# Retention stage: the scaling of q is issued one block earlier, and the loop over two halves of heads is split in two

## The chip, the cores and the metric

The kernel runs on all 8 cores of one Trainium2 chip. Each core takes 2048 of 16384 tokens and runs the same program without talking to the others. The metric is the device time of the slowest core, in microseconds.

## The reference

One transformer layer on `x` of shape (1, 16384, 1024), float32: retention (16 heads, key size 64, value size 128, chunks of 64 tokens), then a mixture of 8 experts of which each token uses two. The lines that matter here:

```python
q, k = _rope(q, k)
q = q * DK ** (-0.5)
dq = gamma[:, None] ** (i + 1.0)
def step(S, inp):
    qi, ki, vi = inp
    o_inter = jnp.einsum('bhcd,bhde->bhce', qi * dq[None, :, :, None], S)
    A = jnp.einsum('bhid,bhjd->bhij', qi, ki) * Dmat[None]
    o_intra = jnp.einsum('bhij,bhje->bhie', A, vi)
    S = gC[None, :, None, None] * S + jnp.einsum('bhjd,bhje->bhde', ki * dkv[None, :, :, None], vi)
    return (S, o_inter + o_intra)
...
rms = o * jax.lax.rsqrt(jnp.mean(o * o, axis=-1, keepdims=True) + 1e-05) * g_norm_w
o = rms * (g * jax.nn.sigmoid(g))
return o.reshape(b, t, H * DV) @ Wo
```

## The kernel before

A small recorder (class KB) takes every operation with the buffers that it reads and writes. It appends the operation to its engine's stream in the order of the Python code and puts a semaphore wait in front of it where another engine's operation has to be done first. So each engine runs its operations strictly in the order in which the code emits them; a later one never passes a waiting one. DMAs of this stage are issued by SP (SyncE), with the same rule.

The program has three stages with barriers between them. The prefix stage computes layer norm and projections for the core's own tokens and for the tokens ahead of them, whose k and v give the starting state `Sf`; it stores q, k, v and g of the own tokens in memory. The retention stage (`_retention`) follows, then the experts (`_ffn`), which start by loading their first weights.

`_retention` walks over 16 blocks of 128 tokens (`tau`). At the top of a block, `tau_loads(tau + 1)` issues three loads through SP: q and k of the next block into one of two buffers each (`qtk`, shown as r_q, and `ktk`, r_k), and x into the accumulator `accS`. Then:

- VectorE multiplies q of this block by `dq128`, in place (L971).
- TensorE transposes k (L976) and q (L986) into `pTr`; ScalarE copies them (L992, L998) to `kTs` and `LT`; TensorE transposes q once more (L981) and ScalarE copies it (L1001).
- Two chunks of 64 tokens follow (`ci`). Each loads k, v and g through SP (g into the single buffer `grc`, r_g). ScalarE applies Silu to g (L1009) and copies the state into the lower rows of `RT` (L1011). VectorE then decays the state (L1016), scales k (L1021), and multiplies the scores, which TensorE has made in pA (L1025), by the mask (L1031).
- Within a chunk, a loop over two halves of 8 heads (`hh`). TensorE writes the output of 8 heads into the upper 64 rows of `pO` (L1038). ScalarE copies it to `osb` (L1045) and squares it into `osq` (L1048). TensorE writes the k-v products of these heads into the other 64 rows of `pO` (L1053), and VectorE adds them to the state (L1060). Then VectorE sums the squares (L1065), ScalarE takes the root (L1069), VectorE takes the reciprocal (L1072) and multiplies by it (L1077) and by the gate (L1079). TensorE transposes the result (L1084), and ScalarE copies it to `o3T` (L1094). Both halves use the same `pO`.
- At the end of the block TensorE multiplies by Wo (L1103, 32 matmuls) and VectorE adds the product to `accS` (L1109). In blocks 1 to 4 a router for the block before follows (`p2_router`, L708 to L787): a second layer norm, the gate's scores and the two best experts.

The order on each engine is thus the order of the code, and the change is one of that order.

Of the kernel before, what the change touches and what calls it, by code (L numbers as in the profile page):

```python
# [11 lines left out]
ALU = mybir.AluOpType  # L12
# [3 lines left out]
H = 16  # L16
# [254 lines left out]
def build_nc(cfg: CFG):  # L271
# [34 lines left out]
    with ExitStack() as ctx:  # L306
# [341 lines left out]
        if STAGE >= 2:  # L648
            with ExitStack() as p1:
                punits = _retention(nc, p1.enter_context, kb, cfg, ap, q_s, b_qs, k_s, b_ks,  # L650
                                    v_s, b_vs, g_s, b_gs, ident, b_ident, Sf, b_Sf, accS, b_accT,
                                    cst, b_cst, ln2T, b_ln2T, We, b_WeT_tau, WeT, b_WeTf)
                kb.barrier()
# [138 lines left out]
def _retention(nc, e, kb, cfg, ap, q_s, b_qs, k_s, b_ks, v_s, b_vs, g_s, b_gs,  # L792
               ident, b_ident, Sf, b_Sf, accS, b_accT, cst, b_cst,
               ln2T, b_ln2T, We, b_WeT_tau, WeT, b_WeTf):
    E = kb.emit
# [5 lines left out]
      writes=[b_wo], kind="d")  # L801
    dq128 = e(nc.sbuf_tensor("dq128S", [128, H], F32)); b_dq = Buf()
# [8 lines left out]
    for dst, bf, nm in ((dq128, b_dq, "dq128"), (dkv128, b_dkv, "dkv128"),  # L811
                        (lamH, b_lam, "lamH"), (dmat2, b_dm, "dmat2"), (gncol, b_gnc, "gncol")):
        E("sync", lambda X, d=dst, n=nm: X.dma_start(out=d[:], in_=ap[n]),
          writes=[bf], kind="d")
    E("scalar", lambda X: X.activation(wo[:], wo[:], AF.Identity, scale=gncol[:]),
      reads=[b_wo, b_gnc], writes=[b_wo])
    E("gpsimd", lambda X: X.dma_start(out=gwT[:].rearrange("p (a n) -> p a n", a=8),
                                      in_=ap["gate_wT"].rearrange("(a p) n -> p a n", p=128)),
      writes=[b_gwT], kind="d")
# [4 lines left out]
    qtk = [e(nc.sbuf_tensor(f"r_q{i}", [128, D], BF16)) for i in range(NB)]  # L824
    b_qtk = [Buf() for _ in range(NB)]
    qdq, b_qdq = qtk, b_qtk
# [68 lines left out]
    def emit_comp(u):  # L895
        wb = u % 2
        ex, h8 = u // 8, u % 8
        for ht in range(4):
            def f(X, wb=wb, ht=ht):
                for kt in range(8):  # L900
                    ins = X.matmul(pHi[:, :],
                                   w18[wb][:, kt * 512 + ht * 128: kt * 512 + (ht + 1) * 128],
                                   ln2T[:, kt * TBr: kt * TBr + 512],
                                   start=(kt == 0), stop=(kt == 7))
                return ins
            E("tensor", f, reads=[b_w18[wb], b_ln2T[0]], writes=[b_pHi])
            def f(X, ex=ex, h8=h8, ht=ht):
                bcol = ex * 32 + h8 * 4 + ht
                return X.activation(hTi[:, ht * 512:(ht + 1) * 512], pHi[:, :], AF.Gelu,
                                    bias=b1Li[:, bcol:bcol + 1])  # L910
            E("scalar", f, reads=[b_pHi, b_b1i], writes=[b_hTi])
        for m in range(4):
            for nb_ in range(2):
                def f(X, wb=wb, m=m, nb_=nb_):
                    for kt in range(4):
                        ins = X.matmul(pXi[:, :],
                                       hTi[:, kt * 512 + m * 128: kt * 512 + (m + 1) * 128],
                                       w28[wb][:, kt * 1024 + nb_ * 512: kt * 1024 + (nb_ + 1) * 512],
                                       start=(kt == 0), stop=(kt == 3))
                    return ins  # L920
                E("tensor", f, reads=[b_hTi, b_w28[wb]], writes=[b_pXi])
                sl = slice(m * D + nb_ * 512, m * D + (nb_ + 1) * 512)
                E("vector", lambda X, sl=sl, m=m, ex=ex: X.scalar_tensor_tensor(
                    accS[:, sl], pXi[:, :], We[:, m * NE + ex: m * NE + ex + 1],
                    accS[:, sl], op0=ALU.mult, op1=ALU.add),
                  reads=[b_pXi, b_WeT_tau[m], b_accT[m]], writes=[b_accT[m]])
# [8 lines left out]
    def ld(dst, src, bw, br=()):  # L935
        E("sync", lambda X, d=dst, s=src: X.dma_start(out=d, in_=s),
          reads=list(br), writes=list(bw), kind="d")
# [16 lines left out]
    def tau_loads(tau):  # L954
        buf = tau % NB
        ld(qtk[buf][:], q_s[tau * 128:(tau + 1) * 128, :], [b_qtk[buf]], [b_qs])
        ld(ktk[buf][:], k_s[tau * 128:(tau + 1) * 128, :], [b_ktk[buf]], [b_ks])
        ld(accS[:, tau * D:(tau + 1) * D].rearrange("p (o d) -> p o d", o=1),
           ap["x_loc"][tau * 128:(tau + 1) * 128, :].rearrange("(o t) d -> t o d", o=1),
           [b_accT[tau]])  # L960

    tau_loads(0)
    for tau in range(cfg.ntau):
        buf = tau % NB
        if tau + 1 < cfg.ntau:
            tau_loads(tau + 1)

        def f(X, buf=buf):
            d3 = dq128[:].unsqueeze(2).broadcast_to((128, H, 64))
            q3 = qtk[buf][:].rearrange("p (h d) -> p h d", h=H)  # L970
            return X.tensor_tensor(q3, q3, d3, ALU.mult)  # L971
        E("vector", f, reads=[b_qtk[buf], b_dq], writes=[b_qdq[buf]])

        def fk(X, buf=buf):
            for h in range(H):
# [8 lines left out]
        def fqup(X, buf=buf):  # L984
# [6 lines left out]
          reads=[b_ktk[buf], b_qdq[buf], b_ident], writes=[b_pTr])  # L991
        E("scalar", lambda X: X.activation(kTs[0:64, :], pTr[0:64, 0:H * 128], AF.Identity),  # L992
          reads=[b_pTr], writes=[b_kTs])
        for ci_ in range(2):
# [7 lines left out]
          reads=[b_pTr], writes=[b_qTs])  # L1002

        for ci in range(2):
# [5 lines left out]
              reads=[b_grc], writes=[b_grc])  # L1010
            E("scalar", lambda X, ci=ci: X.activation(RT[ci][64:128, :], Sf[64:128, :], AF.Identity),  # L1011
              reads=[b_Sf], writes=[b_RT[ci]])
# [10 lines left out]
            def f(X, ci=ci):  # L1023
# [9 lines left out]
              reads=[b_pA, b_dm], writes=[b_LT[ci]])  # L1033
            for hh in range(2):
                hs = range(hh * 8, hh * 8 + 8)
                def f(X, ci=ci, hs=hs):
# [7 lines left out]
                cols = slice(hh * 1024, (hh + 1) * 1024)  # L1044
                E("scalar", lambda X, cols=cols: X.activation(osb[0:64, cols], pO[0:64, 0:1024],  # L1045
                                                              AF.Identity),
                  reads=[b_pOo], writes=[b_osb[hh]])
                E("scalar", lambda X, cols=cols: X.activation(osq[0:64, cols], pO[0:64, 0:1024],  # L1048
                                                              AF.Square),
                  reads=[b_pOo], writes=[b_osq[hh]])  # L1050
                def f(X, ci=ci, hs=hs):
                    for h in hs:
# [7 lines left out]
                E("vector", lambda X, cols=cols: X.tensor_add(Sf[64:128, cols],  # L1060
                                                              Sf[64:128, cols], pO[64:128, 0:1024]),
                  reads=[b_Sf, b_pOkv], writes=[b_Sf])
                sq = ssq[:, ci * H + hh * 8: ci * H + (hh + 1) * 8]
                rc = rstt[:, ci * 32 + hh * 8: ci * 32 + (hh + 1) * 8]
                E("vector", lambda X, sq=sq, cols=cols: X.tensor_reduce(  # L1065
# [2 lines left out]
                  reads=[b_osq[hh]], writes=[b_rstt[ci][hh]])  # L1068
                E("scalar", lambda X, sq=sq, rc=rc: X.activation(  # L1069
                    rc[0:64, :], sq[0:64, :], AF.Sqrt, bias=cst[0:64, 0:1], scale=cst[0:64, 1:2]),  # L1070
                  reads=[b_rstt[ci][hh], b_cst], writes=[b_rstt[ci][hh]])
                E("vector", lambda X, rc=rc: X.reciprocal(rc[0:64, :], rc[0:64, :]),  # L1072
                  reads=[b_rstt[ci][hh]], writes=[b_rstt[ci][hh]])
                def f(X, rc=rc, cols=cols):
# [6 lines left out]
                  reads=[b_osb[hh], b_grc], writes=[b_o4h[hh]])  # L1081
# [18 lines left out]
        def f(X):  # L1100
# [10 lines left out]
          reads=[b_accT[tau], b_pA], writes=[b_accT[tau]])  # L1111
# [129 lines left out]
```

How the kernel before makes its waits and increments, by code:

```python
            def run(eng_obj):  # L161
                for item in self.stream[e]:
                    if isinstance(item, _Rec):
                        ins = item.fn(eng_obj)
                        if item.tagged:
                            if item.kind == "d":
                                ins.then_inc(self.sems[(e, "d", item.slot)], 16)
                            else:
                                ins.then_inc(self.sems[(e, "c")], 1)
                    else:
                        _, dep = item
                        if dep.kind == "d":
                            eng_obj.wait_ge(self.sems[(dep.eng, "d", dep.slot)], dep.val * 16)
                        else:
                            eng_obj.wait_ge(self.sems[(dep.eng, "c")], dep.val)
```

## Time and profile before

| what | value |
|---|---|
| timed runs | 7720.48 and 8097.12 us, median 7908.8 us |
| the profiled execution | 7719.41 us |
| its span, slowest core | 7717.8 us |
| spans of the 8 cores | 7695.7 to 7717.8 us |
| granted TensorE clock, mean over the span | 0.882 to 0.884 |
| busy: TensorE, VectorE, ScalarE | 75%, 29%, 29% |
| retention stage, from its first loads to its last block | about 2284 to 3772 us |

The profile is one execution on the slowest core. Times in its listings are microseconds from the start of the span. PE is TensorE's matmuls, DVE is VectorE, ACT is ScalarE, SPq the issue of DMAs by SyncE. An entry ends with the idle time of its engine before it and what ended that. A matmul's end is modelled, since matmuls are pipelined. The granted clock is a share of full speed: 0.50 is 1.2 GHz and 1.00 is 2.4 GHz.

### The profile page before, as it was taken

Reading aid. Unit: us, or ns where it says so; the run is one execution under the profiler, and the core shown is the slowest. Engines: PE = TensorE matmul, PEld = TensorE weight load, DVE = VectorE, ACT = ScalarE, POOL = GpSimd, SP = SyncE. Lnnn points to the kernel's source line nnn. Section 1 sums busy time; section 2 is a strip of 40 time slices with the busy share of each in tenths; the row PEclk is TensorE's granted clock in tenths of the full one; section 3 lists DMA queues with packets and bytes.
Section 4 is the critical chain, followed back from the end, with each engine's and each line's share of the span. In section 5 each row is a group of like instructions: output and inputs, shape, how many; then the busy total and the mean of one; then the engine's idle time right before and its main releaser. Section 6 shows DMA issues by size and latency. Waiting matters only on the chain.

```text
span 7717.8 us, 80494 instructions; the slowest of 8 cores (7695.7 to 7717.8 us)
## 1 busy us (share of the span) xinstructions
PE 5802.5 (75%) x29760; PEld 2761.1 (36%) x29760; DVE 2270.4 (29%) x3092; ACT 2226.3 (29%) x3034; POOL 66.8 (1%) x82
## 2 busy tenths in 40 slices
PE   2878788788972223222348999999999999999998
PEld 1434334343431112222113444444444444444443
DVE  1434444443433333333222122122222122122221
ACT  4434344343323333333332111111111111111111
POOL 0000000000000000000000000000000000000000
PEclk9999999999985555555669999999999999999999
DMA  7222222222121101111302122122122122122121
GB/s 173 67 90 78 77 81 71 90 73 78 47 70 39 30 26 35 30 39 27 54 1 44 22 44 44 22 44 44 23 44 44 22 44 44 23 44 44 23 44 44
DMA packets 143721, 383.26 MB, mean 50 GB/s; under 512 B 12132, under 2 KB 15972, under 8 KB 139252
## 3 DMA queue, kind: packets, MB, share of 16 engines
q0 software_dynamic: 74992, 151.07, 11.4%
q1 hardware_dynamic: 68356, 227.05, 9.3%
q8 instruction: 255, 4.18, 0.2%
q14 instruction: 118, 0.97, 0.0%
HBM read 487.20 MB, written 41.94 MB: 69 GB/s over the span
## 4 chain that ended last, share of the span: by engine, by line
PE 68%; ACT 10%; DVE 10%; issue 7%; DMA 5%; DVEq 0%; ACTq 0%; SPq 0%; POOL 0%; POOLq 0%
PE f_pX L1219 23%; PE f_pH L1202 23%; PE pP L453 15%; DMA xsw<-x_pref 2%; PE pA L1103 2%; ACT f_hT L1210 1%; ACT xsw L407 1%; ACT lnxT L447 1%; DMA r_g<-g_s 1%; DVE r_o L1077 1%; DVE r_o L1079 1%; DVE r_ssq L1065 1%; PE pO L1038 1%; PE pO L1053 1%; DVE SfS L1060 1%
## 5 line engine op out<-in xcount | busy, mean ns | idle before, releaser
L1219 PE MATMUL f_pX<-f_w2q,f_hT 128*128 128x512 bf16 x8192 | 1788.6, 379 | 147.0 <-ACT f_hT L1210 147.0
L1202 PE MATMUL f_pH<-ln2TS,f_w1q 128*128 128x512 bf16 x8192 | 1797.9, 380 | 21.6 <-DMA f_w1q<-w 20.9
L1226 DVE SCALAR_TENSOR_TENSOR accS<-f_pX,WeS,accS 128x512 f32<-128x512 f32 x1024 | 769.2, 751 | 2963.9 <-PE f_pX L1219 2963.9
L1210 ACT ACTIVATE f_hT<-f_pH,f_b1L 128x512 bf16<-128x512 f32 x1024 | 703.8, 687 | 2933.9 <-PE f_pH L1202 2933.8
L1219 PEld LDWEIGHTS f_pX<-f_w2q,f_hT 128*128 128x128 bf16 x8192 | 792.2, 98 | 1143.4 <-issue 207.1
L1202 PEld LDWEIGHTS f_pH<-ln2TS,f_w1q 128*128 128x128 bf16 x8192 | 803.1, 98 | 997.2 <-issue 37.3
L453 PE MATMUL pP<-wvS,lnxT 128*128 128x512 bf16 x4096 | 936.0, 387 | 263.7 <-ACT kfS L538 237.1
L453 PEld LDWEIGHTS pP<-wvS,lnxT 128*128 128x128 bf16 x4096 | 399.3, 99 | 795.9 <-issue 356.7
L546 DVE CAST vbf<-pP 128x512 bf16<-128x512 f32 x256 | 177.0, 691 | 1098.8 <-PE pP L453 1098.7
L453 PE MATMUL pP<-wkS,lnxT 128*128 128x512 bf16 x2048 | 478.3, 388 | 0.1
L538 ACT ACTIVATE vbf<-pP 128x512 bf16<-128x512 f32 x256 | 152.9, 597 | 837.4 <-PE pP L453 760.7
L1084 PE MATMUL pO3T<-identS,r_o 64*128 64x64 bf16 x512 | 37.2, 233 | 441.5 <-DVE r_o L1079 441.5
L1038 PE MATMUL pO<-r_RT,r_LT 128*64 128x128 bf16 x512 | 66.9, 312 | 360.8 <-DVE r_LT L1031 360.8
L453 PEld LDWEIGHTS pP<-wkS,lnxT 128*128 128x128 bf16 x2048 | 200.4, 100 | 226.8 <-issue 20.2
L538 ACT ACTIVATE kfS<-pP 128x512 f32<-128x512 f32 x288 | 170.8, 593 | 187.1 <-PE pP L453 136.4
L579 PE MATMUL pKV<-vbf,kdw 128*64 128x128 bf16 x1792 | 136.7, 236 | 98.4 <-DVE kdw L575 75.7
L1016 DVE TENSOR_TENSOR SfS<-SfS,lamHS 64x2048 f32<-64x2048 f32 x32 | 73.3, 2289 | 462.4 <-ACT r_RT L1011 462.4
L443 PE MATMUL pT<-identS,lnx 128*128 128x128 bf16 x1024 | 84.7, 230 | 145.2 <-ACT lnx L432 145.2
L1084 PEld LDWEIGHTS pO3T<-identS,r_o 64*128 64x128 bf16 x512 | 28.8, 120 | 455.1 <-issue 455.1
L1038 PEld LDWEIGHTS pO<-r_RT,r_LT 128*64 128x64 bf16 x512 | 52.5, 167 | 367.1 <-issue 364.2
L407 ACT ACTIVATE xsw<-xsw 128x1024 f32<-128x1024 f32 x128 | 134.5, 1051 | 161.3 <-DMA xsw<-x_pref 155.9
L579 PEld LDWEIGHTS pKV<-vbf,kdw 128*64 128x64 bf16 x1792 | 117.7, 120 | 138.5 <-issue 138.5
(167 smaller groups left out, 3465.0 us busy)
## 6 DMA issues: line engine op xcount, KB each, us to landing
f_w1q<-w POOLq DMA_DIRECT2D x32, 2048.0 KB, 13.6
f_w2q<-w POOLq DMA_DIRECT2D x32, 2048.0 KB, 14.2
xsw<-x_pref SPq DMA_DIRECT2D x112, 512.0 KB, 3.8
xt<-x_pref SPq DMA_DIRECT2D x112, 512.0 KB, 4.5
g_s<-gf SPq DMA_DIRECT2D x16, 1024.0 KB, 5.4
r_g<-g_s SPq DMA_DIRECT2D x32, 512.0 KB, 4.8
xsw<-x_loc SPq DMA_DIRECT2D x16, 512.0 KB, 3.5
xt<-x_loc SPq DMA_DIRECT2D x16, 512.0 KB, 4.3
```

The source lines that it names most:

```text
L407: E("scalar", lambda X: X.activation(xsw[b][:], xsw[b][:], AF.Identity, accum_out=lnsm[:, slot:slot + 1]), reads=[b_xsw[b]], writes=[b_xsw ...
L443: E("tensor", lambda X, pT=pT: [X.transpose(pT[:, b * 128:(b + 1) * 128], src_sb[:, b * 128:(b + 1) * 128], ident[:]) for b in range(8)][- ...
L453: ins = X.matmul(pP[:, qb * 512:(qb + 1) * 512], lnxT_[:, kt * 128:(kt + 1) * 128], w_sb[:, kt * wstride + wcol0: kt * wstride + wcol0 + 512],
L538: E("scalar", lambda X, qt=qt, qb=qb: X.activation(dst_sb[:, qt * 512:(qt + 1) * 512], pP[:, qb * 512:(qb + 1) * 512], AF.Identity), reads ...
L546: E("vector", lambda X, qt=qt, qb=qb: X.tensor_copy(dst_sb[:, qt * 512:(qt + 1) * 512], pP[:, qb * 512:(qb + 1) * 512]), reads=[b_pP[qb]], ...
L579: ins = X.matmul(pKV[64:128, h * DV:(h + 1) * DV], kdw[buf][:, h * 64:(h + 1) * 64], vbf[buf][:, h * DV:(h + 1) * DV], start=(ti == 0 and ...
L1038: ins = X.matmul(pO[0:64, (h % 8) * DV:(h % 8 + 1) * DV], LT[ci][:, h * 64:(h + 1) * 64], RT[ci][:, h * DV:(h + 1) * DV], start=(h % 4 == ...
L1103: ins = X.matmul(pA[:, nb_ * 512:(nb_ + 1) * 512], o3T[:, kt * 128:(kt + 1) * 128], wo[:, kt * D + nb_ * 512: kt * D + (nb_ + 1) * 512], s ...
L1202: ins = X.matmul(pH[hb][:, :], w1q[wb][:, kt * 1024 + ht * 128: kt * 1024 + (ht + 1) * 128], ln2T[:, kt * TB + tg * 512: kt * TB + (tg + 1 ...
L1210: return X.activation(hT[tgb][:, ht * 512:(ht + 1) * 512], pH[hb][:, :], AF.Gelu, bias=b1L[:, bcol:bcol + 1])
L1219: ins = X.matmul(pX[nb_][:, :], hT[tgb][:, kt * 512 + m * 128: kt * 512 + (m + 1) * 128], w2q[wb][:, kt * 1024 + nb_ * 512: kt * 1024 + (n ...
L1226: E("vector", lambda X, sl=sl, tau=tau, ex=ex, nb_=nb_: X.scalar_tensor_tensor(accS[:, sl], pX[nb_][:, :], We[:, tau * NE + ex: tau * NE + ...
```

## The change

Two edits, both in `_retention`. The multiplication of q by `dq128` moves out of the block's body into `tau_loads`, behind the three loads. Since `tau_loads(tau + 1)` is called at the top of block `tau`, VectorE now scales there the q of the next block and no longer that of its own; the first block's is scaled before the loop. And the loop over the halves is cut in two: the first loop holds the matmuls into `pO`, the two evacuations and the state add of both halves, the second one everything from the sum of squares to the copy into `o3T`. What is computed is unchanged. The lines behind the cut move down by two: L1065 of before is L1067 after, L1103 is L1105.

```diff
@@ tau_loads
            ap["x_loc"][tau * 128:(tau + 1) * 128, :].rearrange("(o t) d -> t o d", o=1),
            [b_accT[tau]])
 
+        def f(X, buf=buf):
+            d3 = dq128[:].unsqueeze(2).broadcast_to((128, H, 64))
+            q3 = qtk[buf][:].rearrange("p (h d) -> p h d", h=H)
+            return X.tensor_tensor(q3, q3, d3, ALU.mult)
+        E("vector", f, reads=[b_qtk[buf], b_dq], writes=[b_qdq[buf]])
+
     tau_loads(0)
     for tau in range(cfg.ntau):
         buf = tau % NB
         if tau + 1 < cfg.ntau:
             tau_loads(tau + 1)
-
-        def f(X, buf=buf):
-            d3 = dq128[:].unsqueeze(2).broadcast_to((128, H, 64))
-            q3 = qtk[buf][:].rearrange("p (h d) -> p h d", h=H)
-            return X.tensor_tensor(q3, q3, d3, ALU.mult)
-        E("vector", f, reads=[b_qtk[buf], b_dq], writes=[b_qdq[buf]])
@@ the loop over the halves
                 E("vector", lambda X, cols=cols: X.tensor_add(Sf[64:128, cols],
                                                               Sf[64:128, cols], pO[64:128, 0:1024]),
                   reads=[b_Sf, b_pOkv], writes=[b_Sf])
+            for hh in range(2):
+                cols = slice(hh * 1024, (hh + 1) * 1024)
                 sq = ssq[:, ci * H + hh * 8: ci * H + (hh + 1) * 8]
                 rc = rstt[:, ci * 32 + hh * 8: ci * 32 + (hh + 1) * 8]
```

VectorE at the border between two blocks. In the rows before, the product with Wo is added to `accS`, then q of the block that begins (here in buffer r_q0) is scaled:

```order
L1079 TENSOR_TENSOR r_o4<-r_o,r_g 64x1024
L1109 TENSOR_TENSOR accS<-accS,pA 128x1024
L971 TENSOR_TENSOR r_q0<-r_q0,dq128S 128x1024
L1016 TENSOR_TENSOR SfS<-SfS,lamHS 64x2048
L1021 TENSOR_TENSOR r_kc<-r_kc,dkv128S 64x1024
```

After, at the same border, the instruction stands in the same place, but it works on the other buffer:

```order
L1081 TENSOR_TENSOR r_o4<-r_o,r_g 64x1024
L1111 TENSOR_TENSOR accS<-accS,pA 128x1024
L965 TENSOR_TENSOR r_q1<-r_q1,dq128S 128x1024
L1016 TENSOR_TENSOR SfS<-SfS,lamHS 64x2048
L1021 TENSOR_TENSOR r_kc<-r_kc,dkv128S 64x1024
```

The block that begins transposes r_q0, which was scaled one block before. No other row moves at this place, and SP's order of loads is the same in both kernels.

VectorE within one chunk, before. SfS is the state, r_osq the squares, r_o the output and r_o4 the gated output:

```order
L1031 TENSOR_TENSOR r_LT1<-pA,dmat2S 64x1024
L1060 TENSOR_TENSOR SfS<-SfS,pO 64x1024
L1065 TENSOR_REDUCE r_ssq<-r_osq 64x8
L1072 RECIPROCAL r_rst<-r_rst 64x8
L1077 TENSOR_TENSOR r_o<-r_o,r_rst 64x1024
L1079 TENSOR_TENSOR r_o4<-r_o,r_g 64x1024
L1060 TENSOR_TENSOR SfS<-SfS,pO 64x1024
L1065 TENSOR_REDUCE r_ssq<-r_osq 64x8
```

and after:

```order
L1031 TENSOR_TENSOR r_LT1<-pA,dmat2S 64x1024
L1060 TENSOR_TENSOR SfS<-SfS,pO 64x1024 x2
L1067 TENSOR_REDUCE r_ssq<-r_osq 64x8
L1074 RECIPROCAL r_rst<-r_rst 64x8
L1079 TENSOR_TENSOR r_o<-r_o,r_rst 64x1024
L1081 TENSOR_TENSOR r_o4<-r_o,r_g 64x1024
L1067 TENSOR_REDUCE r_ssq<-r_osq 64x8
```

The second half's state add has moved in front of the first half's sum of squares.

TensorE within one chunk, before. The rows are the scores, then for each half the output, the k-v products and the transposes:

```order
L1025 MATMUL pA<-r_qT,r_kT 64x64 x16
L1038 MATMUL pO<-r_RT1,r_LT1 64x128 x8
L1053 MATMUL pO<-r_RT1,r_kc 64x128 x8
L1084 MATMUL pO3T<-identS,r_o4 128x64 x8
L1038 MATMUL pO<-r_RT1,r_LT1 64x128 x8
L1053 MATMUL pO<-r_RT1,r_kc 64x128 x8
L1084 MATMUL pO3T<-identS,r_o4 128x64 x8
L1103 MATMUL pA<-woS,r_o3T 128x512 x32
```

and after:

```order
L1025 MATMUL pA<-r_qT,r_kT 64x64 x16
L1038 MATMUL pO<-r_RT1,r_LT1 64x128 x8
L1053 MATMUL pO<-r_RT1,r_kc 64x128 x8
L1038 MATMUL pO<-r_RT1,r_LT1 64x128 x8
L1053 MATMUL pO<-r_RT1,r_kc 64x128 x8
L1086 MATMUL pO3T<-identS,r_o4 128x64 x16
L1105 MATMUL pA<-woS,r_o3T 128x512 x32
```

All four groups into `pO` now stand ahead of the transposes. ScalarE's order changes alike: copy and Square of both halves, then for each half the root and the copy into `o3T`.

## Rows read from the trace of the kernel before

**Rows 1.** The page: granted clock in 40 slices; load of g (us to landing last).

```profile
PEclk9999999999985555555669999999999999999999
...
r_g<-g_s SPq DMA_DIRECT2D x32, 512.0 KB, 4.8
```

**Rows 2.** Waits from 2286 to 3772 us: us in total, times, longest.

```profile
DVE SfS L1016 <- ACT r_RT L1011: 462.4, 32, 55.5
...
PE pTr L976 <- DVE r_q L971: 39.6, 15, 2.7
```

**Rows 3.** Timeline of one border between two blocks: start, us, instruction, idle before.

```profile
3072.74 9.30 PE L1103 MATMUL pA<-woS,r_o3T 128*128 128x512 bf16 x32 [0.84 <-ACT r_o3T L1094]
...
3082.15 1.22 DVE L1109 TENSOR_TENSOR accS<-accS,pA 128x1024 f32<-128x1024 f32 x1 [11.19 <-PE pA L1103]
...
3083.29 1.22 DVE L971 TENSOR_TENSOR r_q<-r_q,dq128S 128x1024 bf16<-128x1024 bf16 x1
...
3084.65 1.57 PE L976 MATMUL pTr<-identS,r_k 128*64 128x128 bf16 x13 [2.61 <-DVE r_q L971]
...
3087.85 1.87 ACT L992 ACTIVATE r_kT<-pTr 64x2048 bf16<-64x2048 bf16 x1 [15.25 <-PE pTr L986]
```

**Rows 4.** Timeline: the load of a q, as SP issues it.

```profile
3038.25 0.52 SPq L936 DMA_DIRECT2D r_q<-q_s  x1
```

**Rows 5.** Timeline of two other borders, the first of them behind a router.

```profile
2522.74 1.56 PE L976 MATMUL pTr<-identS,r_k 128*64 128x128 bf16 x13 [2.72 <-DVE r_q L971]
...
3170.47 0.89 PE L976 MATMUL pTr<-identS,r_k 128*64 128x128 bf16 x13 [2.61 <-DVE r_q L971]
...
3172.32 1.87 ACT L992 ACTIVATE r_kT<-pTr 64x2048 bf16<-64x2048 bf16 x1 [13.43 <-PE pTr L986]
```

**Rows 6.** Stretches inside the transposes of two borders; PEclk is the granted clock.

```profile
core 7: us, PE busy (x) PEld busy (x) DVE busy (x) ACT busy (x) POOL busy (x), PEclk, DMA share, GB/s
3084.60:3086.00 1.40, 1.35 (x14) 1.38 (x16) 0.00 (x0) 0.00 (x0) 0.00 (x0) 0.50 0.00 0
...
3170.40:3171.10 0.70, 0.63 (x12) 0.66 (x13) 0.00 (x0) 0.00 (x0) 0.00 (x0) 1.00 0.00 0
```

**Rows 7.** Timeline of one chunk, from its first pO matmul to the next load of g.

```profile
3139.28 1.03 PE L1038 MATMUL pO<-r_RT,r_LT 128*64 128x128 bf16 x8 [13.48 <-DVE r_LT L1031]
...
3141.33 1.00 ACT L1048 ACTIVATE r_osq<-pO 64x1024 f32<-64x1024 f32 x1
...
3141.41 1.22 DVE L1060 TENSOR_TENSOR SfS<-SfS,pO 64x1024 f32<-64x1024 f32 x1 [2.49 <-PE pO L1053]
...
3142.65 1.21 DVE L1065 TENSOR_REDUCE r_ssq<-r_osq 64x8 f32<-64x1024 f32 x1
...
3143.94 1.28 ACT L1069 ACT_TABLE_LOAD   x1 [1.60 <-DVE r_ssq L1065]
...
3147.35 1.22 DVE L1079 TENSOR_TENSOR r_o<-r_o,r_g 64x1024 bf16<-64x1024 f32 x1
...
3148.71 0.58 PE L1084 MATMUL pO3T<-identS,r_o 64*128 64x64 bf16 x8 [7.41 <-DVE r_o L1079]
...
3149.22 1.06 PE L1038 MATMUL pO<-r_RT,r_LT 128*64 128x128 bf16 x8
...
3149.39 0.60 ACT L1094 ACTIVATE r_o3T<-pO3T 128x512 bf16<-128x512 bf16 x1 [3.76 <-PE pO3T L1084]
...
3151.38 1.22 DVE L1060 TENSOR_TENSOR SfS<-SfS,pO 64x1024 f32<-64x1024 f32 x1 [2.81 <-PE pO L1053]
...
3152.62 1.21 DVE L1065 TENSOR_REDUCE r_ssq<-r_osq 64x8 f32<-64x1024 f32 x1
...
3153.92 0.39 ACT L1069 ACTIVATE r_rst<-r_ssq,cstS 64x8 f32<-64x8 f32 x1 [1.62 <-DVE r_ssq L1065]
...
3156.04 1.22 DVE L1079 TENSOR_TENSOR r_o<-r_o,r_g 64x1024 bf16<-64x1024 f32 x1
...
3157.33 0.45 SPq L936 DMA_DIRECT2D r_g<-g_s  x1
```

## The prediction

> **What bounds the kernel now.** I read the page's row of the granted TensorE clock first [rows 1]. Its 40 slices of 193 us show three stages: near full clock at first, then 5 and 6 tenths in a run of slices in the middle, then near full clock to the end. The low stretch, from about 2284 to 3772 us, is the retention stage, the only one that the change touches. The stages prefix, retention and experts follow one another with barriers between, and the expert stage loads its first weights only after its barrier, so what retention saves comes off the end.
>
> Inside retention I read the waits [rows 2]. Nobody is saturated: VectorE waits 462.4 us, 32 times, for the state's copy on ScalarE, and TensorE 39.6 us, 15 times, for the scaled q. The stage is one chain that passes from engine to engine, so each term has to be read off the handovers.
>
> Two handovers matter. The first is the border between two blocks of 128 tokens [rows 3]. The output projection (32 matmuls of L1103) ends at 3082.04; VectorE adds it to the residual (L1109), then scales q (L971), and only then may TensorE transpose k and q at 3084.65, after 2.61 us idle. ScalarE copies the result at 3087.85. The second is the chunk of 64 tokens [rows 7]: two halves of 8 heads, one after the other, each with two matmul groups into the one tile pO, two evacuations on ScalarE, and on VectorE a state add, a reduce, a reciprocal and two multiplications, with a square root on ScalarE. A chunk ends for the next one when the last L1079 frees r_g, because SP issues the next load of g then (3157.33 in the chunk shown) and the next Silu, state copy and state decay stand behind it.
>
> **Part one, the scaling of q a block earlier.** The instruction is the same and is issued 16 times as before; only its place in VectorE's order and which block it serves change. No DMA moves, since SP's order is unchanged. TensorE no longer has anything to wait for after the projection: the q of the coming block was scaled one whole block before. Term a: the 39.6 us of [rows 2] go, 15 waits of 2.61 to 2.72 us (16 blocks have 15 borders; four of them have a router, and there the wait of 2.72 stands behind the router's last matmuls [rows 5]). Besides, back-to-back groups of TensorE need not wait for the modelled end of the last matmul (379 ns long, while 32 of them take 9.30 us, so the array starts them closer than that): some 0.16 us a border, 2.4 us in all. Sum 42.0.
>
> What is late next? ScalarE has been idle for 15.25 us when it takes the copy at 3087.85 [rows 3], so it can take it earlier. The scaling now runs beside the transposes, and VectorE's next work, the state decay, needs the state's copy, which ScalarE makes only after its three copies of transposes and the Silu, so the 1.22 us of the scaling are covered. What is new is that it waits for the load of the following block's q, with the decay, the k scaling and L1031 queued behind it on VectorE and TensorE behind those. That load is issued at 3038.25 for an instruction that stands at 3083.29 [rows 4], 45 us earlier, while a load of g, twice as large, lands in 4.8 us [rows 1]. In the first block both loads of q are issued together, but there ScalarE first has to scale the whole of Wo, and VectorE's decay stands behind that. I price the new wait at nothing; without that cover it would cost the missing time once a border.
>
> Term b is the clock. In the border above, the group of 32 transposes (16 of k, 16 of q, before the copy) runs at 0.50 and takes 3.20 us from its start to ScalarE's copy; in the next border it runs at 1.00 and takes 1.85 [rows 3, 5, 6]. Seven of the eleven borders without a router are of the slow kind, four of the fast; the clock rises during the projection and has fallen again when the transposes begin 2.61 us late. If the transposes start at once, they run on the projection's fast clock. 7 x 1.35 = 9.4 us. The bounds are 0 and 15 x 1.35 = 20; I take 9.4, nearest the rows, since behind a router there is no long matmul group.
>
> The Trainium skill, page "TensorE: Matmul & The Clock Gate", Part 4 (PE-mode transpose), says that transposes do not count as TensorE activity, so they would not keep the fast clock. The window at 3170.40 shows transposes running at 1.00 [rows 6]; whether they alone would hold that level no row shows. By the page's rule term b could be cut as far as nothing, which would make the sum 64 us.
>
> **Part two, the two loops over the halves.** Counts are unchanged. The order becomes: both halves' matmuls, evacuations and state adds first, then both halves' reduce to transpose. Take pO's first matmul, 3139.28, as zero [rows 7]. The state add of half 0 starts at 2.13 and its Square ends at 3.05. The second half's pO group waits for that Square, since both halves use one tile, so it starts at 3.05 + 0.14 (the handover from the end of L1079 to the transposes, 3148.57 to 3148.71) = 3.19. Its state add follows 2.16 later (3149.22 to 3151.38), at 5.35. The reduce of half 0 now stands behind it, at 5.35 + 1.24 = 6.59, where it was at 3.37: the first half is 3.22 us later. From reduce to L1079 it takes 4.70 (3142.65 to 3147.35), table load included: 11.29. L1079 takes 1.22, and the reduce of half 1 follows at 12.53. It was at 3152.62 - 3139.28 = 13.34, because between the end of L1079 and this reduce TensorE did the transposes, pO and the k-v group, and VectorE the state add, 4.05 us together. So the second reduce is 0.81 us earlier. ScalarE takes back a little: the copy of the transposes (L1094) now stands in front of the second square root. It starts at 11.29 + 1.36 + 0.68 = 13.33 and ends at 13.93, where the root could have started at 12.53 + 1.30 = 13.83. With 0.02 between two of its instructions that takes 0.12. Hence 0.69 us a chunk, and for 32 chunks, as many as the state has copies [rows 2], 22.1 us.
>
> That is a small rest of two large numbers, so its bounds are wide. If VectorE could do the first reduce without being held, the whole 4.03 us would go: +129 us. If the first half is 3.22 us later and the second does not move up, it costs 32 x 3.22 = 103 us. I take 22.1, because every spacing in the sum is a row and both ends need a dependency that the listing doesn't show. The state is complete 6.7 us earlier too, but its copy stands behind the Silu, which waits for g; and the k and v loads are issued earlier, which helps nobody for the same reason.
>
> **Sum.** 42.0 + 9.4 + 22.1 = 73.5 us. Against the profiled execution's 7719.4 that gives 7645.9, 0.95% less. The profiled time agrees with the lower of the two timed runs (7720.48); the median shown, 7908.8, is the middle between that and 8097.12, and a forecast made for it would be 190 us higher for no reason in the kernel.
>
> **Rivals.**
> 1. Part two gives nothing: the second square root, held by the copy in front of it, or one more handover eats the 0.69. For it: it is the small rest of two large numbers. Against: each spacing was read. Only part one counts: 7719.4 - 51.4 = 7668.
> 2. The activation table is loaded early. In the trace the 1.28 us load of the square root's table starts only after the reduce (3143.94), though ScalarE had been idle since 3142.33 [rows 7]. With the new order ScalarE is idle from about 6.2 to 7.9. If the load went ahead there, 1.28 x 32 = 41 us more: 7605. Against it: the same idle stretch before did not pull it forward.
> 3. No help from the clock: the fast clock of the projection ends with it and the transposes stay at 0.50, as in seven of eleven borders now, because they do not hold it. 7646 + 9 = 7655. For it: the seven borders; against it: in four the fast level outlasted 2.61 us of idleness. (This is the case that the Trainium skill's "TensorE: Matmul & The Clock Gate", Part 4, speaks for.)
> 4. Slower than before: the new place of the second state add. VectorE takes the adds and reduces in order, so all of half 0 hangs on TensorE's second k-v group. If that add starts late, for instance because the pO group is slowed beside the evacuation and add that read the same tile, each microsecond is paid 32 times. Part one's 51.4 us are used up when half 1 is 51.4 / 32 = 1.6 us later than before, that is when the add starts over 2.3 us after my 5.35. The bound of this case is the 3.22 us with nothing won: 7719.4 - 51.4 + 103 = 7771. Against it: in the trace the group takes 1.03 us in half 0 and 1.06 in half 1, the same within 3%.
> 5. The change does not do what it says: TensorE still waits at the border. The semaphore that it waits for counts VectorE's instructions in order, and the scaling now stands long before the last one that TensorE waited for anyway, so this has no support. 7719.4 - 22.1 = 7697.
>
> **How the numbers follow.** Forecast, both parts and the clock, 7646: 0.60. Case 1, 7668: 0.14. Case 2, 7605: 0.05. Case 3, 7655: 0.10. Case 4, 7771: 0.05. Case 5, 7697: 0.03; the rest, 0.03, is anything else. The range reaches from 7600 to 7705: it holds the forecast, cases 1, 2, 3 and 5 with the scatter of a run (before's profiled and lower timed run differ by 1 us), and leaves out case 4, the rest and the outer part of the bounds of part two. A measurement of this kernel tells about 2% (154 us) from no change. None of the cases reaches that; both outer bounds of part two together with part one (7719 - 51 - 129 = 7539) would give 2.3%. So same 0.93, faster by over 2% 0.05, slower by over 2% 0.02.
>
> **What would show it.** In the changed profile: TensorE's wait for r_q gone and the k transposes starting within 0.2 us of the projection; a clock near 1.00 in them in nearly all eleven plain borders; in a chunk the two state adds at 2.1 and 5.35 us after pO and the two reduces at 6.6 and 12.5; a plain block of 128 tokens shorter by 2.8 + 1.4 us, and by another 1.35 where its transposes were slow; the stages before and after unchanged. Wrong would be: a wait of VectorE on the load of q, a first table load before the reduce, a second reduce later than 13.34, or an expert stage of another length.

## The result and the profile after

| | before | after |
|---|---|---|
| median of all timed runs | 8114.57 us (19 runs) | 8085.36 us (22 runs) |
| lowest run | 7707.38 us | 7640.0 us |
| profiled execution | 7719.41 us | 7643.33 us |
| span of the slowest core | 7717.8 us | 7641.7 us |

In more than half of the runs of either kernel one die or both show a lower granted clock and take some per cent longer, which puts both medians above 8000 us; the comparison here and in the experiments uses the other runs, or the cores of one die where it says so. The ratio after to before is 0.9903, 95% interval 0.9871 to 0.9934: 1.0% less, beyond its interval but inside the 2% that counted as no change. The forecast was 7645.9 us against 7719.4, a ratio of 0.9905. The stated range, 7600 to 7705 us, doesn't hold the median of all runs.

All of the difference lies in the retention stage. From the load of Wo to the start of the last projection matmul it took 2286.3 to 3768.0 = 1481.7 us before, and takes 2283.3 to 3690.3 = 1407.0 us after, 74.7 less. From there to the end it is 3949.8 before and 3951.4 after. The two ends, in the listing of the instructions that touch Wo, first before and then after:

```profile
L1103 PE MATMUL pA<-woS,r_o3T x512: 379/379/634, 2409.3 to 3768.0; 128*128 128x512 bf16 x171
L799 POOL DMA_DIRECT2D woS<-L_attn_Wo x1: 1146/1146/1146, 2286.3 to 2286.3; - x1
...
L1105 PE MATMUL pA<-woS,r_o3T x512: 379/379/634, 2404.8 to 3690.3; 128*128 128x512 bf16 x171
L799 POOL DMA_DIRECT2D woS<-L_attn_Wo x1: 1146/1146/1146, 2283.3 to 2283.3; - x1
```

The waits of the stage, which answer to [rows 2] (us in total, times, longest):

```profile
DVE SfS L1016 <- ACT r_RT L1011: 409.7, 32, 49.9
...
DVE SfS L1060 <- PE pO L1053: 143.1, 64, 2.6
...
PE pO L1038 <- ACT r_osq L1048: 41.2, 32, 1.3
...
PE pTr L976 <- DVE r_q L965: 12.0, 1, 12.0
```

TensorE's 15 waits for the scaled q are gone; the one that is left is in the first block, before anything else can run. VectorE's wait for the state's copy has shrunk by 53 us. There is one new wait in every chunk, 32 times 1.3 us: the second pO group for the first half's Square, the place that the prediction named. And in the first block VectorE waits once for the load of the second block's q (8.1 us), under the scaling of Wo on ScalarE; from the load of Wo to the first projection the two kernels take 123.0 and 121.5 us.

The border between two blocks, which answers to [rows 3], first the timeline and then the granted clock in the two groups of transposes (the column behind the five engines):

```profile
3115.94 10.00 PE L1105 MATMUL pA<-woS,r_o3T 128*128 128x512 bf16 x32 [0.84 <-ACT r_o3T L1096]
3125.87 0.91 PE L976 MATMUL pTr<-identS,r_k 128*64 128x128 bf16 x13
3126.05 1.22 DVE L1111 TENSOR_TENSOR accS<-accS,pA 128x1024 f32<-128x1024 f32 x1 [12.05 <-PE pA L1105]
...
3127.18 1.22 DVE L965 TENSOR_TENSOR r_q<-r_q,dq128S 128x1024 bf16<-128x1024 bf16 x1
3127.75 1.87 ACT L992 ACTIVATE r_kT<-pTr 64x2048 bf16<-64x2048 bf16 x1 [11.95 <-PE pTr L986]
```

```profile
core 4: us, PE busy (x) PEld busy (x) DVE busy (x) ACT busy (x) POOL busy (x), PEclk, DMA share, GB/s
3125.90:3127.70 1.80, 1.75 (x33) 1.59 (x32) 1.65 (x2) 0.00 (x0) 0.00 (x0) 1.00 0.00 0
```

The k transposes start before the modelled end of the projection, at 1.00 of the clock, and ScalarE has its input 1.88 us later. The scaling of q runs beside them. All eleven borders without a router look like this.

The second chunk of a block, which answers to [rows 7]:

```profile
3091.72 2.29 DVE L1016 TENSOR_TENSOR SfS<-SfS,lamHS 64x2048 f32<-64x2048 f32 x1 [10.20 <-ACT r_RT L1011]
...
3096.76 1.03 PE L1038 MATMUL pO<-r_RT,r_LT 128*64 128x128 bf16 x8 [13.31 <-DVE r_LT L1031]
...
3098.89 1.23 DVE L1060 TENSOR_TENSOR SfS<-SfS,pO 64x1024 f32<-64x1024 f32 x1 [2.38 <-PE pO L1053]
3100.07 1.03 PE L1038 MATMUL pO<-r_RT,r_LT 128*64 128x128 bf16 x8 [1.29 <-ACT r_osq L1048]
...
3102.20 1.23 DVE L1060 TENSOR_TENSOR SfS<-SfS,pO 64x1024 f32<-64x1024 f32 x1 [2.09 <-PE pO L1053]
...
3103.44 1.21 DVE L1067 TENSOR_REDUCE r_ssq<-r_osq 64x8 f32<-64x1024 f32 x1
3104.73 1.28 ACT L1071 ACT_TABLE_LOAD   x1 [1.55 <-DVE r_ssq L1067]
...
3109.28 1.21 DVE L1067 TENSOR_REDUCE r_ssq<-r_osq 64x8 f32<-64x1024 f32 x1
...
3110.18 0.60 ACT L1096 ACTIVATE r_o3T<-pO3T 128x512 bf16<-128x512 bf16 x1 [3.77 <-PE pO3T L1086]
3110.68 0.38 ACT L1071 ACTIVATE r_rst<-r_ssq,cstS 64x8 f32<-64x8 f32 x1
...
3112.78 1.22 DVE L1081 TENSOR_TENSOR r_o<-r_o,r_g 64x1024 bf16<-64x1024 f32 x1
```

With 3096.76 as zero: state adds at 2.13 and 5.44 (forecast 2.13 and 5.35), reduces at 6.68 and 12.52 (6.59 and 12.53), the last multiplication at 16.02. In [rows 7] that one was at 16.76, so the cut gives 0.74 us here, where 0.69 was forecast.

### The profile page after: what moved, and what is told of

It is laid out like the page before. It is cut to its first block, busy times and chain, and to the rows that moved or that the text cites. A ratio compares the mean times of both kernels' runs of the same rounds, so it can differ in the third digit from the quotient of the medians.

```text
span 7641.7 us, 80535 instructions; the slowest of 8 cores (7611.1 to 7641.7 us)
## 1 busy us (share of the span) xinstructions
PE 5794.1 (76%) x29760; PEld 2750.7 (36%) x29760; DVE 2267.8 (30%) x3092; ACT 2221.5 (29%) x3034; POOL 66.8 (1%) x82
## 4 chain that ended last, share of the span: by engine, by line
PE 68%; ACT 11%; issue 8%; DVE 8%; DMA 5%; ACTq 0%; DVEq 0%; SPq 0%; POOL 0%; POOLq 0%
PE f_pX L1221 23%; PE f_pH L1204 23%; PE pP L453 15%; DMA xsw<-x_pref 2%; PE pA L1105 2%; ACT f_hT L1212 1%; ACT xsw L407 1%; ACT lnxT L447 1%; DMA r_g<-g_s 1%; DVE r_o L1079 1%; DVE r_o L1081 1%; PE pO L1038 1%; ACT r_RT L1011 1%; ACT r_g L1009 1%; PE pKV L579 1%
## 5 line engine op out<-in xcount | busy, mean ns | idle before, releaser
L579 PE MATMUL pKV<-vbf,kdw 128*64 128x128 bf16 x1792 | 136.2, 236 | 98.2 <-DVE kdw L575 75.5
```

Of the source, the lines that this page charges most:

```text
L579: ins = X.matmul(pKV[64:128, h * DV:(h + 1) * DV], kdw[buf][:, h * 64:(h + 1) * 64], vbf[buf][:, h * DV:(h + 1) * DV], start=(ti == 0 and ...
```

## The experiments

Every kernel ran beside the kernel before, on the same chip. Two lengths are read from each profile. The block period is the mean from one projection to the next in the ten blocks behind the last router, on the slowest core: 85.76 us before and 80.95 after. The length of the retention stage, from the load of Wo to the start of the last projection matmul, is given as the median of the eight cores: 1479.0 us before and 1403.5 after. The rest of the kernel varies by itself (the prefix stage took 2270.1 us in one profile and 2283.5 in another, as medians, with the same code), so a small difference is told better by the stage than by the whole time.

**1. Each edit by itself, and a part of the border's wait put back.** The first kernel keeps the old loop over the halves:

```diff
-            for hh in range(2):
-                cols = slice(hh * 1024, (hh + 1) * 1024)
                 sq = ssq[:, ci * H + hh * 8: ci * H + (hh + 1) * 8]
```

> Only the scaling of q a block earlier, one loop over the halves as before. My theory: the borders lose the 2.6 us wait (42 us) and the slow clock in the transposes (9 us), the chunks are as before, so 51 us less than 7719: 7668. In its profile no wait of TensorE for r_q, and the second reduce of a chunk at 13.3 us after pO. Rival (all of the gain is in the two loops, the border is hidden by something else): 7719, no difference. Rival (the two edits only pay together): between the two, with the sum of both single edits unequal to the 74 us of both.

Measured: 7667.4 and 7668.0 us, before 7709.9 to 7724.7 (nine runs). In its profile the border is that of the changed kernel and the chunk that of the kernel before; the period is 82.45, the stage 1430.7 us.

```profile
3129.52 9.38 PE L1103 MATMUL pA<-woS,r_o3T 128*128 128x512 bf16 x32 [0.84 <-ACT r_o3T L1094]
3138.83 0.91 PE L976 MATMUL pTr<-identS,r_k 128*64 128x128 bf16 x13
```

The second kernel is the kernel before with the cut alone:

```diff
+            for hh in range(2):
+                cols = slice(hh * 1024, (hh + 1) * 1024)
                 sq = ssq[:, ci * H + hh * 8: ci * H + (hh + 1) * 8]
```

> Only the loop over the halves cut in two; q is scaled at the head of its own block as before. My theory: 32 chunks by 0.7 us, 22 to 24 us less: 7696. The wait of TensorE for r_q stays at about 40 us and some of the transposes at the borders run at the slow clock. Rival 1 of the prediction (the cut gives nothing): 7719. Rival 4 (the second state add in front of the first reduce costs more than it gives): 7740 or more.

Measured: 7692.8, 7693.0, 7696.8 and 7731.9 us, ratio 0.9983, interval 0.9961 to 1.0004. The interval alone doesn't tell it from no change. The three runs that agree lie 13 to 17 us below the lowest run of before. The fourth is the profiled one; what makes it longer lies behind the retention stage, 3994.3 us on the slowest core where it was 3949.8. Its retention stage took 1459.0 us, 20.0 less than before. The period is 84.83, and the waits say what each edit does:

```profile
PE pO L1038 <- ACT r_osq L1048: 41.4, 32, 1.5
PE pTr L976 <- DVE r_q L971: 39.7, 15, 2.8
```

Against the 7716 us in the middle of before's runs the first edit gives 49 us and the second 23, together 72; both in one kernel give 7716 - 7643 = 73. So neither rival (all in one edit, or only together) holds. The lengths of the stage say the same with a small rest: 48.3 and 20.0 us alone, 75.5 together, so some 7 us come only with both. About 4 of them lie at the borders. With the cut alone the transposes were slow more often than before: fast in 3 of 11 plain borders on the slowest core and in 25 of 88 on all eight cores, where the kernel before had 4 of 11 and 47 of 88; from their start to ScalarE's copy it took 44.4 us over the 15 borders and no longer 40.3. Why the cut lets the clock fall more often is not shown. The scaling a block earlier had them fast in all 88.

The third kernel makes the first transposes of a block wait for the residual add of the block before:

```diff
-          reads=[b_ktk[buf], b_qdq[buf], b_ident], writes=[b_pTr])
+          reads=[b_ktk[buf], b_qdq[buf], b_ident] + ([b_accT[tau - 1]] if tau else []), writes=[b_pTr])
```

> The changed kernel, but the first transposes of a block also wait for VectorE's add of the block before to accS, which puts some 1.5 us of idleness in front of them at the 11 borders without a router, where before it was 2.6 and in the changed kernel none. If the clock survives a gap of that length, the transposes stay at the fast clock and the time is 7642 + 11 x 1.5 = 7659. If any gap there gives the clock back, seven or so of the eleven are slow again: 7659 + 9 = 7668. Either way the rise against the changed kernel must be 15 us or more, or the idle time at the border was not on the path.

Measured: 7650.7 and 7651.5 us, some 8 above the changed kernel, where at least 15 was stated. A third run, 7722.5 us, is the profiled one; its slowest core spent 4024.2 us behind the retention stage, 73 more than the changed kernel's. The wait is there, and it did not cost the clock: the k transposes took 0.89 us in all eleven plain borders, and were fast in all 88 of the eight cores.

```profile
PE pTr L976 <- DVE accS L1111: 16.2, 11, 1.5
```

Part of the price came back five microseconds later: the second group of q transposes (L981) has 278 ns as its mean matmul where the changed kernel has 307, since it fell into the fast stretch more often. The start of ScalarE's first copy is 1.2 us later after each projection (corrected by 0.38 for the first matmul, which the records lack), the start of its copy of the second q group only 0.8. Over all eight cores the period grew by 1.04 us (80.84 to 81.88 in the mean), 11 us for eleven borders, and the stage by 14.9. So the idle time was on the path, and cost 1.0 of its 1.5 us a border. The statement "15 us or more" took it at its full length, and the measured time doesn't bear that out.

**2. The clock taken apart from the wait.** The kernel before, with matmuls behind the projection that compute nothing that is used:

```diff
         E("tensor", f, reads=b_o3T + [b_wo], writes=[b_pA])
+        def ff(X):
+            for j in range(10):
+                ins = X.matmul(pO[0:64, 0:512], ident[:, 0:64], wo[:, 0:512],
+                               start=True, stop=True)
+            return ins
+        E("tensor", ff, reads=[b_ident, b_wo], writes=[b_pOo])
```

> The kernel before, where TensorE still waits 2.6 us for the scaled q at every border, but ten matmuls of 512 columns whose result nobody reads stand behind the projection; at the fast clock they take 2.2 us and end before q is ready. It is work added. It takes the clock (term b of the prediction) out of the wait (term a). If idleness at the border is what gives the clock back, the k transposes run at the fast clock in all eleven plain borders, where seven were slow, and the time falls by about 9 us to 7705. If the transposes themselves let it go, as the Trainium skill's page TensorE: Matmul & The Clock Gate suggests for transpose mode, or if the clock falls at its own time, some stay slow and the time stays at 7715 or rises.

The fastest run took 7691.9 us, beside 7707.0 and 7713.2 of before. The slowest core of a die took 7686.0 to 7691.1 us in four cases, and 7697.6 to 7711.6 in the twelve of before, 15 less in the mean; the retention stage took 1463.8 us, 15.2 less. So added work on TensorE made the kernel about 15 us faster. The border in its profile:

```profile
3063.72 2.35 PE L1111 MATMUL pO<-woS,identS 128*64 128x512 bf16 x10
...
3065.03 1.22 DVE L971 TENSOR_TENSOR r_q<-r_q,dq128S 128x1024 bf16<-128x1024 bf16 x1
3066.40 0.89 PE L976 MATMUL pTr<-identS,r_k 128*64 128x128 bf16 x13 [0.34 <-DVE r_q L971]
...
3068.25 1.87 ACT L992 ACTIVATE r_kT<-pTr 64x2048 bf16<-64x2048 bf16 x1 [14.61 <-PE pTr L986]
...
3072.20 1.05 PE L981 MATMUL pTr<-identS,r_q 128*64 128x128 bf16 x16 [4.05 <-ACT r_LT L998]
```

```profile
core 1: us, PE busy (x) PEld busy (x) DVE busy (x) ACT busy (x) POOL busy (x), PEclk, DMA share, GB/s
3066.40:3068.20 1.80, 1.75 (x32) 1.59 (x32) 0.00 (x0) 0.00 (x0) 0.00 (x0) 1.00 0.00 0
```

The k transposes still wait for q, but all eleven groups run in 0.89 us where seven took 1.46 to 1.57; on all eight cores 85 of 88 are fast, where it was 47. That is term b without term a. In the last ten blocks, in the mean of the eight cores, a block is shorter by 0.67 us between the transposes' start and ScalarE's first copy, and by 0.31 from there to its copy of the second q group, which also runs at the fast clock more often (at this border 1.05 us for 16 matmuls and not 1.89). That makes some 11 us for eleven borders. Another 0.33 us a block lies in the wait for the load of g in the second chunk (11.56 us and not 11.89 from the last multiplication by the gate to the decay), where TensorE's clock plays no part; it is not an effect that the added matmuls are shown to have. A row of transposes without matmuls in front was not tried. The Trainium skill, "TensorE: Matmul & The Clock Gate", Part 4, says that transposes don't engage the fast clock; these rows show them running at it once matmuls have raised it.

**3. What holds the chunk.** The prediction's fourth rival was the second state add in front of the first reduce. This kernel takes it away. The diff ends where the second loop goes on as before:

```diff
                   reads=[b_Sf, b_pOkv], writes=[b_Sf])
-            for hh in range(2):
-                cols = slice(hh * 1024, (hh + 1) * 1024)
                 sq = ssq[:, ci * H + hh * 8: ci * H + (hh + 1) * 8]
-                rc = rstt[:, ci * 32 + hh * 8: ci * 32 + (hh + 1) * 8]
                 E("vector", lambda X, sq=sq, cols=cols: X.tensor_reduce(
                     sq[0:64, :], osq[0:64, cols].rearrange("p (h v) -> p h v", h=8),
                     AX.X, ALU.add),
                   reads=[b_osq[hh]], writes=[b_rstt[ci][hh]])
+            for hh in range(2):
+                sq = ssq[:, ci * H + hh * 8: ci * H + (hh + 1) * 8]
+                rc = rstt[:, ci * 32 + hh * 8: ci * 32 + (hh + 1) * 8]
                 E("scalar", lambda X, sq=sq, rc=rc: X.activation(
                     rc[0:64, :], sq[0:64, :], AF.Sqrt, bias=cst[0:64, 0:1], scale=cst[0:64, 1:2]),
                   reads=[b_rstt[ci][hh], b_cst], writes=[b_rstt[ci][hh]])
+            for hh in range(2):
+                cols = slice(hh * 1024, (hh + 1) * 1024)
+                rc = rstt[:, ci * 32 + hh * 8: ci * 32 + (hh + 1) * 8]
```

> The changed kernel, but each half's sum of squares stands right behind its own state add, in the first loop, and the two square roots stand in front of the rest of the second loop. This takes away what the cut paid with: the first reduce behind the second state add. In the changed kernel's profile a chunk goes from pO to the last multiplication by the gate in 16.02 us. My theory (the chunk is one chain, and the cut left the first reduce, its table load and its root waiting for the second add): first reduce at 3.4, table load at 6.4, roots at 7.7 and 8.2, last L1084 at 12.7 us, so 3.3 x 32 = 106 us less than the changed kernel's 7642: 7537. Rival (the second state add is not what holds the chunk, VectorE's or ScalarE's sheer work is): under 30 us, 7612 or more.

The five runs took 7660.8 to 8345.0 us, and the comparison rests on the cores of one die in two of them: the slowest took 7526.5 and 7520.9 us, where the changed kernel's slowest core took 7641.7. That is 115 and 121 us less, where 106 was expected. But the kernel before was itself faster beside these runs, 7703.9, 7705.0 and 7712.1 us, than beside the earlier ones (7716 in the middle), so up to some 10 us of a difference to the changed kernel, here and in experiments 4 to 6, are not the edit's. The retention stage took 1296.3 us (the median of cores 2, 3, 6 and 7; on the other four most transposes at the borders were slow, and it took 1304.4 to 1311.0), which is 107 less than the changed kernel's. The period is 74.21. Its second chunk:

```profile
3104.07 1.03 PE L1038 MATMUL pO<-r_RT,r_LT 128*64 128x128 bf16 x8 [14.70 <-DVE r_LT L1031]
...
3107.45 1.21 DVE L1064 TENSOR_REDUCE r_ssq<-r_osq 64x8 f32<-64x1024 f32 x1
...
3109.54 1.00 ACT L1048 ACTIVATE r_osq<-pO 64x1024 f32<-64x1024 f32 x1
...
3110.56 1.28 ACT L1071 ACT_TABLE_LOAD   x1
...
3116.72 1.22 DVE L1084 TENSOR_TENSOR r_o<-r_o,r_g 64x1024 bf16<-64x1024 f32 x1
```

The first reduce is back at 3.38 us, the table load follows the second Square without a wait at 6.49, and the last multiplication is at 12.65 and no longer at 16.02. 3.37 x 32 = 108 us.

**4. The table load taken off the path.** One more square root of one number behind the evacuations of a chunk, written to a buffer `pre` of its own, whose allocation is not shown:

```diff
+            E("scalar", lambda X: X.activation(pre[0:64, :], cst[0:64, 1:2], AF.Sqrt),
+              reads=[b_cst], writes=[b_pre])
             for hh in range(2):
                 cols = slice(hh * 1024, (hh + 1) * 1024)
```

> The changed kernel with one more square root of one number on ScalarE, behind the two pairs of evacuations, so that the table load of 1.28 us does not wait for the reduce. It is work added, its result is used by nobody. My theory: ScalarE is idle there from 6.4 us after pO, so the load runs before the reduce ends at 7.9, the first root moves from 9.3 to 8.1 and the chunk's end by 1.1: 32 x 1.1 = 35 us less, 7607. Rival: the load is not on the path, or the added instruction costs what it gives: 7642 to 7655.

Measured: 7594.9, 7602.2 and 7602.6 us, ratio to before 0.9859 (0.9831 to 0.9888); 40 to 47 below the changed kernel. The retention stage took 1364.1 us, 39 less; 35 was expected.

```profile
3077.68 1.01 ACT L1049 ACTIVATE r_osq<-pO 64x1024 f32<-64x1024 f32 x1
...
3078.71 1.28 ACT L1064 ACT_TABLE_LOAD   x1
3078.95 1.21 DVE L1070 TENSOR_REDUCE r_ssq<-r_osq 64x8 f32<-64x1024 f32 x1
3080.00 0.20 ACT L1064 ACTIVATE r_pre<-cstS 64x1 f32<-64x1 f32 x1
3080.25 0.39 ACT L1074 ACTIVATE r_rst<-r_ssq,cstS 64x8 f32<-64x8 f32 x1
```

The load runs beside the reduce, and a chunk ends 1.29 us earlier (the last multiplication at 14.73). So the table load of rival 2 was on the path and does not move forward by itself: it starts when the instruction that needs it may start. The Trainium skill, "ScalarE: Activation LUTs", What ACT_TABLE_LOAD costs, puts a drain of about 1.38 us on top of each load of 1.28; the rows show the next activation 1.30 us after the load's start, and hiding it gave 1.29, so here a load costs its own length.

**5. The state's copy in front of the Silu.**

```diff
-            E("scalar", lambda X: X.activation(grc[0:64, :], grc[0:64, :], AF.Silu),
-              reads=[b_grc], writes=[b_grc])
             E("scalar", lambda X, ci=ci: X.activation(RT[ci][64:128, :], Sf[64:128, :], AF.Identity),
               reads=[b_Sf], writes=[b_RT[ci]])
+            E("scalar", lambda X: X.activation(grc[0:64, :], grc[0:64, :], AF.Silu),
+              reads=[b_grc], writes=[b_grc])
```

> The changed kernel with two ScalarE instructions of a chunk exchanged: the state's copy in front of the Silu of g. The prediction said that the earlier state helps nobody because the copy stands behind the Silu, which waits for the load of g. My theory: in the second chunk of a block the copy then starts when ScalarE has copied the transposes, 6.5 us earlier, in the first chunk 3.2 us earlier (table load and Silu), and the Silu fits beside VectorE's decay, k scaling and mask: 16 x 9.7 = 156 us less, 7486. Rival (g is needed so early that its load, 4.8 us, is late at the gate instead): half of that or less, 7565.

Measured: 7471.4 and 7475.1 us, ratio to before 0.9697 (0.9669 to 0.9725), 167 to 171 below the changed kernel. The retention stage took 1246.0 us, 157.5 less, where 156 was expected; the period is 70.98. In the second chunk VectorE's decay now waits 3.68 us, where it waited 10.20, and the load of g lands in the shadow of it:

```profile
3129.09 1.91 ACT L1009 ACTIVATE r_RT<-SfS 64x2048 bf16<-64x2048 f32 x1
...
3131.09 2.29 DVE L1016 TENSOR_TENSOR SfS<-SfS,lamHS 64x2048 f32<-64x2048 f32 x1 [3.68 <-ACT r_RT L1009]
...
3133.54 1.28 ACT L1011 ACT_TABLE_LOAD   x1 [2.55 <-DMA r_g<-g_s]
```

**6. Both orders together** (the edits of 3 and 5).

> The changed kernel with the early reduces and the state's copy ahead of the Silu, both together. If the two places are links of one chain, they add up: 106 + 156 = 262 us less, 7380. Rival: with the chunk's body 3.3 us shorter the load of g is issued no earlier relative to the next gate and a new wait for it or for the v load takes back part: 7430 to 7460.

Measured: 7368.1, 7368.5 and 7371.2 us, ratio to before 0.9562 (0.9540 to 0.9584). The expected 7380 assumed that the two add up. They do: the retention stage took 1139.0 us, 264.5 less than the changed kernel's, where the two alone gave 107 and 157.5. That the time is 273 less and not 262 is mostly the rest of the kernel, whose two parts were 9 us shorter than in the changed kernel's profile (medians 2270.1 and 3948.2 us, beside 2276.7 and 3950.7). The period is 64.36 us, 25% less than before. This is the version to keep: it computes the same and beats both kernels.

## Why the prediction was right or wrong

- **The number, 7645.9.** The profiled execution took 7643.33 us; of the nine executions that the comparison uses eight took 7640.0 to 7648.8, and one 7691.1. The ratio was forecast as 0.9905 and measured as 0.9903.
- **The range was wrong.** The step that failed is the last sentence of the sum together with the range: that a forecast for the median shown "would be 190 us higher for no reason in the kernel", and that the scatter of a run is the 1 us between two runs of before. The 22 runs reach from 7640 to 8425 us, 14 of them lie above 7705, and their median is 8085.36. The two runs that stood ahead of the prediction, 7720 and 8097, already showed it; a range for the median of runs had to reach there, whatever the kernel does.
- **Term a, 42.0 us.** Right in mechanism, a little high in size. The k transposes start 9.22 us after the projection's start where it was 11.83, so 2.61 us a plain border and not 2.77 (2.61 + 0.16); over all 15 borders these distances shrank from 237.4 to 196.2 us, 41.2. The 2.4 us for overlapping matmuls lie within the variation of the projection's own length.
- **Term b, 9.4 us.** Right: eleven of eleven plain borders are fast, and the time from the transposes' start to ScalarE's copy fell from 2.67 to 1.88 us in the mean of ten borders, 0.79 x 11 = 8.7. Experiment 2 shows that it is a term of its own. The seven slow borders were counted on core 7, which has the most of them; over the eight cores 41 of 88 were slow before, and the same time shrank by 0.64 us a border, 7.0 us. What the term missed is that the second q group, too, can be slow or fast; with the gap filled that was worth 0.31 us a block, half as much as the first groups.
- **a + b, 51.4 us.** The first edit alone gave 49, and 48.3 by the length of the stage.
- **Part two, 22.1 us.** 23 alone (20.0 by the stage, since the clock at the borders took some of it back), and 0.74 x 32 = 23.7 by the profile of both. That it came so near is in part luck, since two spacings in it were off and cancelled: from the first half's Square to the second pO group it took 0.26 us, not 0.14, and from the start of L1081 to the second reduce 1.14, not 1.24.
- **The new wait on the load of q, priced at nothing.** Right; VectorE never waits for it behind the first block, and the 8.1 us there are covered.
- **Rivals.** 1, 3, 4 and 5 did not happen. Of 2, the mechanism did not happen by itself, but experiment 4 shows that its price, 41 us, was the right one. Rival 4's place was the right place: the second state add in front of the first reduce costs 3.3 us a chunk, as experiment 3 shows, and the cut is a gain only because it saves 4.0 elsewhere.
- **"The earlier state helps nobody."** Right, for the reason given: with the copy in front of the Silu the wait behind it shrinks by 6.5 us in the second chunk.

## What to carry to other kernels

In a stage that is one chain through three engines, follow the order of each engine's stream from one handover to the next: here reorderings without any change in the work took 4.4% off the kernel, and the first question was always which instruction stands in front of the one that is ready. When a loop is cut in two, look at what the second half's work in the first loop now stands in front of, because the gain may be the small rest of two large numbers. And when the median of a few runs lies far from the lowest, forecast the ratio, and give a range for the median that knows how the runs scatter.

## What the runs showed of the hardware

- Ten useless matmuls in a gap of 2.6 us kept the granted clock at 1.00 for the transposes behind it: 0.89 us and not 1.57 for 13 of them. The kernel became about 15 us faster, some 11 of them in the two groups of transposes.
- A gap of 1.5 us behind the projection did not lose the clock in any of 88 plain borders (eleven on each of eight cores); one of 2.6 us lost it in 41 of 88 before, and in 63 of 88 with the cut alone.
- An activation table load of 1.28 us waits with the instruction that it serves, even when ScalarE is idle. An unused activation of one element (0.20 us) in front of it moves it to where the engine is idle.
